# Conditioned sequence network with a selective scan: state groups of four and two banks alternating over tile boundaries, and another order in the softmax layer

## What was changed

In the Mamba layer the order of the states now differs by tile, so that groups in banks 0 to 3 and in banks 4 and 5 alternate over the boundaries of tiles as well. The middle tiles have six groups each; one group of four is cut into a pair in its low two banks at the end of tile 1 and a pair in its high two at the start of tile 2. The inflow of a tile's first group is made one group ahead, as for every other group. The product dt*u for the next tile, its transposes, its copy and the end of the tile before come one or two states earlier.

In the softmax layer the raw scores of lane 1 alternate with the value projections, lane 1's heads are copied, turned and divided by halves, the layer norms of both lanes are taken before either is normalised, eight warm products stand before the turning of the normed rows, and both lanes are turned before either is projected.

```diff
+ENDS = ((FOUR, 0, 4), (TWO, 4, 2), (FOUR, 6, 4), (TWO, 10, 2), (FOUR, 12, 4))
+TILE_GROUPS = (ENDS,
+               ((TWO, 4, 2), (FOUR, 0, 4), (TWO, 10, 2), (FOUR, 6, 4), (TWO, 12, 2), (LOW, 14, 2)),
+               ((HIGH, 12, 2), (TWO, 14, 2), (FOUR, 0, 4), (TWO, 4, 2), (FOUR, 6, 4), (TWO, 10, 2)),
+               ENDS)
+SHARES = {FOUR: (FOUR, LOW, HIGH), TWO: (TWO,), LOW: (FOUR, LOW), HIGH: (FOUR, HIGH)}
...
+def scanned_first(g):
+    earlier = [i for i in range(g) if GROUPS[i][1] in SHARES[GROUPS[g][1]]]
+    return first_state(earlier[-1] + 1) if earlier else 0
...
@@ make_inflow @@
-            before = {0: N * (m - 1) + 16, 1: N * (m - 1) + 12, 2: N * m + 4, 3: N * m + 6, 4: N * m + 10}[i]
-            if before > 0:
-                pe.wait_ge(state_ready, before)
+            if scanned_first(g) > 0:
+                pe.wait_ge(state_ready, scanned_first(g))
@@ tensor_program, loop over states @@
-                if n in (0, 4, 6, 10):
-                    make_inflow(m, group_of(n) + 1)
+                for g in group_at(s):
+                    if g + 1 < len(GROUPS):
+                        make_inflow(g + 1)
...
-                    if n == 10:
+                    if n == 9:
                         turn_dtu(m + 1)
-                    if m > 0 and n == 14:
+                    if m > 0 and n == 12:
                         turn_y(m - 1)
...
-            if m + 1 < MT:
-                make_inflow(m + 1, 0)
@@ gpsimd_program @@
-                if m + 1 < MT and j == 3:
+                if m + 1 < MT and j == 2:
                     make_dtu(pool, m + 1)
@@ scalar_program @@
+                    if n == 12:
+                        copy_dtu(m + 1)
                     if n == 13:
-                        copy_dtu(m + 1)
                         make_skip(m + 1)
@@ vector_program @@
-            if 0 < m < MT - 1:
-                finish_y(m - 1)
+                if 0 < m < MT - 1 and n == 14:
+                    finish_y(m - 1)
@@ tensor_softmax @@
         for p in LANES:
+            raw_scores(pe, 1, p)
             project_rows(pe, by_row(value_slot[p]), feats[p], w_vo[:, :, 0, :], v_done[p])
-        raw_scores(pe, 1, 0)
+        raw_scores(pe, 1, 2)
         for p in LANES:
             wait(pe, v_ready[p], l)
         turn_max(pe, 0)
-        for g in range(1, GROUPS_OF_HEADS):
-            raw_scores(pe, 1, g)
+        raw_scores(pe, 1, 3)
...
-        turn_heads(pe, 1)
+        pe.wait_ge(yh_begun, 1)
+        turn_heads(pe, 1, 0)
+        wait(pe, yh_ready[1], 0)
+        turn_heads(pe, 1, 1)
+        stay_warm(pe, upper(bank_b[0]), ident, 8)
         for p in LANES:
             turn_normed_y(pe, l, p)
+        for p in LANES:
             project_h(pe, l, p)
@@ scalar_softmax @@
-        act.activation(y_heads[1], by_group(head_slot), ACT.Copy)
+        act.activation(y_heads[1][:, 2:4, :], by_group(head_slot)[:, 2:4, :], ACT.Copy)
@@ vector_end, l == 1 @@
             for p in LANES:
-                divide_heads(dve, p)
+                for half in range(2):
+                    divide_heads(dve, p, half)
                 wait(dve, y_ready[p], l)
                 row_stats(dve, p, y[p], y_stats[p])
+            for p in LANES:
                 row_norm(dve, p, l, y[p], y_rstd[p], y_normed[p])
@@ vector_softmax @@
-        values(0)
-        values(1)
-        maxima(1, 0)
+        for p in LANES:
+            maxima(1, p)
+            values(p)
+        maxima(1, 2)
         shift_query(0)
-        for g in range(1, GROUPS_OF_HEADS):
-            maxima(1, g)
+        maxima(1, 3)
         shift_query(1)
@@ copy_heads @@
+        wait(dve, pv_done[1], 0, 2)
+        dve.tensor_copy(y_heads[1][:, 0:2, :], by_group(head_slot)[:, 0:2, :]).then_inc(yh_begun, 1)
```

More of the change, by code:

```diff
@@ L351, in attention_layers @@
     yh_ready, yh_turned, y_inverted = signals("yh_ready"), signals("yh_turned"), signals("y_inverted")
+    yh_begun = sem("yh_begun")
     def turn_rows(pe, target, source, done):
@@ L533, in weigh_values, with turn_heads @@
         last.then_inc(pv_done[p].sem, 1)
-    def turn_heads(pe, p):
-        wait(pe, yh_ready[p], 0)
+    def turn_heads(pe, p, half):
         for t in range(TT):
-            for g in range(SH // HG):
-                last = pe.transpose(turn_slot[p][:, (t * 4 + g) * P:(t * 4 + g + 1) * P],
-                                    y_heads[p][:, g, t * P:(t + 1) * P], ident[:])
+            for i in range(2):
+                at = ((half * TT + t) * 2 + i) * P
+                last = pe.transpose(turn_slot[p][:, at:at + P], y_heads[p][:, 2 * half + i, t * P:(t + 1) * P], ident[:])
         last.then_inc(yh_turned[p].sem, 1)
@@ L588, in tensor_softmax @@
                 if p == 1 and g + 1 == GROUPS_OF_HEADS:
-                    turn_heads(pe, 0)
+                    for half in range(2):
+                        turn_heads(pe, 0, half)
                 weigh_values(pe, p, g)
-        turn_heads(pe, 1)
+        pe.wait_ge(yh_begun, 1)
[3 more added lines that the diff above has]
+        stay_warm(pe, upper(bank_b[0]), ident, 8)
         for p in LANES:
             turn_normed_y(pe, l, p)
+        for p in LANES:
             project_h(pe, l, p)
@@ L675, in scalar_softmax @@
         wait(act, pv_done[1], 0, GROUPS_OF_HEADS)
-        act.activation(y_heads[1], by_group(head_slot), ACT.Copy).then_inc(yh_ready[1].sem, 1)
+        act.activation(y_heads[1][:, 2:4, :], by_group(head_slot)[:, 2:4, :], ACT.Copy).then_inc(yh_ready[1].sem, 1)
         act.activation(warm[:], keep.eps[:], ACT.Silu)
@@ L931, in copy_heads, with divide_heads @@
         dve.tensor_copy(y_heads[0], by_group(head_slot)).then_inc(yh_ready[0].sem, 1)
[L933 to L940, removed]
+        wait(dve, pv_done[1], 0, 2)
+        dve.tensor_copy(y_heads[1][:, 0:2, :], by_group(head_slot)[:, 0:2, :]).then_inc(yh_begun, 1)
+    def divide_heads(dve, p, half):
+        wait(dve, yh_turned[p], 0, half + 1)
+        n = TT * SH // 2
+        got = upper(turn_slot[p]) if half else turn_slot[p][:, 0:512]
+        got = got.rearrange("p (n e) -> p n e", e=VW)
+        rsum = y_rsum[p][:, half * n:(half + 1) * n]
+        dve.reciprocal(rsum, got[:, :, DH:DH + 1].rearrange("p n e -> p (n e)")).then_inc(y_inverted[p].sem, 1)
+        wait(dve, y_inverted[p], 0, half + 1)
+        ins = dve.tensor_tensor(y[p][:, :, half * P:(half + 1) * P].rearrange("p t (h e) -> p t h e", e=DH),
+                                got[:, :, 0:DH].rearrange("p (t h) e -> p t h e", t=TT),
+                                rsum.rearrange("p (t h) -> p t h", t=TT).unsqueeze(3).broadcast_to([P, TT, SH // 2, DH]), ALU.mult)
+        if half == 1:
+            ins.then_inc(y_ready[p].sem, 1)
     def sync_program(sp):
@@ L1085, in attention_layers, with first_state @@
     return x_turned, (sync_program, gpsimd_program, tensor_program, scalar_program, vector_program)
-GROUPS = ((0, 4), (4, 2), (6, 4), (10, 2), (12, 4))
-FOURS, TWOS = (0, 2, 4), (1, 3)
+FOUR, TWO, LOW, HIGH = "four banks", "two banks", "low half of the four", "high half of the four"
+ENDS = ((FOUR, 0, 4), (TWO, 4, 2), (FOUR, 6, 4), (TWO, 10, 2), (FOUR, 12, 4))
[3 more added lines that the diff above has]
+               ENDS)
+GROUPS = [(m,) + group for m in range(MT) for group in TILE_GROUPS[m]]
+SPREADS = ((0, 4), (4, 2), (6, 4), (10, 2), (12, 4), (12, 2), (14, 2))
+SHARES = {FOUR: (FOUR, LOW, HIGH), TWO: (TWO,), LOW: (FOUR, LOW), HIGH: (FOUR, HIGH)}
+def first_state(g):
+    return sum(count for _, _, _, count in GROUPS[0:g])
+def scanned_first(g):
+    earlier = [i for i in range(g) if GROUPS[i][1] in SHARES[GROUPS[g][1]]]
+    return first_state(earlier[-1] + 1) if earlier else 0
+STATES = [(g, GROUPS[g][2] + j) for g in range(len(GROUPS)) for j in range(GROUPS[g][3])]
 PAIRS = N // 2
@@ L1125, in mamba @@
     m_warm = sb("m_warm", [P, TT])
-    spread = [cut("w0" if i < 4 else "y", BLOCKS, QUARTER * 4 if count == 4 else 2 * QUARTER * 2)
-              for i, (_, count) in enumerate(GROUPS)]
+    spread = [cut("w0" if i < 4 else "y", BLOCKS, P) if i < 5 else sb(f"spread{i}", [P, BLOCKS, P]) for i in range(len(SPREADS))]
     decay = [cut("w2", BT) for _ in range(ND)]
@@ L1174, in block_columns, with place_of, inflow_view, group_at @@
         return view.rearrange("p (t k) -> p t k", k=BLOCKS)[:, :, k]
[L1176 to L1182, removed]
+    def place_of(g):
+        place = GROUPS[g][1]
+        return {FOUR: fours, TWO: twos, LOW: fours[:, 0:2 * BT], HIGH: fours[:, 2 * BT:4 * BT]}[place]
+    def inflow_view(s):
+        g, n = STATES[s]
+        return place_of(g).rearrange("p (t j) -> p t j", j=GROUPS[g][3])[:, :, s - first_state(g)]
+    def group_at(s):
+        return [g for g in range(len(GROUPS)) if first_state(g) == s]
     def spread_b(eng, i):
-        first, count = GROUPS[i]
+        first, count = SPREADS[i]
         if count == 4:
@@ L1205, in lane_columns, with c_pair @@
         return slice(b * T, (b + 1) * T)
+    def c_pair(q):
```

(43 more changed lines are left out.)

## The program it belongs to

```python
# layer 1, softmax attention, 16 heads
q, k = xn @ q_w + q_b, xn @ k_w + k_b            # reshaped to heads
att = jax.nn.softmax(einsum('bnhl,bmhl->bnmh', q, k) + (1.0 - mask) * -1000000.0, axis=2)
y = jnp.einsum('bnmh,bmhl->bnhl', att, v).reshape(Bx, Tx, Dx)
h = layer_norm(y, sb_norm_w, sb_norm_b) * (1.0 + scale) + shift
x = x + jax.nn.silu(h) @ out_w + out_b
# layer 3, Mamba: DI = 512 channels, N = 16 states
def step(h, inp):
    dt_t, B_t, C_t, u_t = inp
    dA = jnp.exp(dt_t[:, :, None] * A)
    h = h * dA + (dt_t * u_t)[:, :, None] * B_t[:, None, :]
    y = jnp.einsum('bdn,bn->bd', h, C_t)
    return (h, y)
y = y + u * D_param
y = y * jax.nn.silu(z)
x = x + gate * (y @ out_proj_w.T)
```

## Baseline

| | us |
|---|---|
| median of 3 runs | 281.28 |
| runs | 280.1, 281.28, 295.96 |
| profiled execution | 283.43 |
| span of its slowest core | 281.9 |
| spans of the 8 cores | 276.9 to 281.9 |

### Profiler output for the unedited kernel

How to read it: one execution, slowest core, us unless ns; L and a number is a source line. 1 busy time by engine, 2 the same in 40 slices (tenths; PEclk the granted TensorE clock), 3 DMA queues, 4 the chain that set the end, 5 groups by cost and what they waited for, 6 DMA issues and landing times.

```text
span 281.9 us, 5282 instructions; the slowest of 8 cores (276.9 to 281.9 us)
## 1 busy us (share of the span) xinstructions
PE 224.6 (80%) x1826; PEld 171.9 (61%) x1826; DVE 184.3 (65%) x314; ACT 132.2 (47%) x218; POOL 113.2 (40%) x118
## 2 busy tenths in 40 slices
PE   7697749898669894879889898849696778678984
PEld 7474737766456452658759743438565767566873
DVE  3139883488873106368787293199788688969972
ACT  2506421744004875145342456796738358367500
POOL 4334021230000001212021161659977968998950
PEclk9799977999966998699999999888899799799999
DMA  5999999700000000000000000691000000000002
GB/s 113 105 198 247 277 292 272 254 2 3 0 0 0 2 2 0 0 2 0 1 2 1 0 2 5 194 337 69 3 0 2 1 0 2 1 2 2 0 2 74
DMA packets 9145, 17.42 MB, mean 62 GB/s; under 512 B 1744, under 2 KB 3792, under 8 KB 9120
## 3 DMA queue, kind: packets, MB, share of 16 engines
q1 hardware_dynamic: 8448, 17.01, 22.7%
q10 hardware_dynamic: 672, 0.09, 0.2%
HBM read 16.54 MB, written 0.56 MB: 61 GB/s over the span
## 4 chain that ended last, share of the span: by engine, by line
PE 39%; DVE 19%; issue 13%; POOL 11%; ACT 9%; DMA 6%; DVEq 2%; SPq 1%; POOLq 0%; ACTq 0%
POOL store_emb_w L1251 8%; PE psum L490 6%; PE psum L364 6%; DMA row_vectors<-given_rows 6%; DVE store_linear L1557 5%; PE psum L1264 4%; ACT store_w L1507 3%; PE psum L1313 3%; PE psum L1329 3%; DVE store_scores L898 3%; PE psum L1362 2%; PE psum L358 2%; PE psum L479 2%; PE psum L147 2%; ACT store_emb_w L673 1%
## 5 line engine op out<-in xcount | busy, mean ns | idle before, releaser
L1557 DVE TENSOR_TENSOR_SCAN store_linear<-store_w,psum 128x512 f32<-128x512 f32 x60 | 68.1, 1200 | 15.8 <-ACT store_w L1507 8.4
L1251 POOL TENSOR_TENSOR store_emb_w<-store_linear,store_scores 128x1024 f32<-128x1024 f32 x30 | 70.1, 2362 | 13.0 <-DVE store_linear L1557 11.7
L1507 ACT ACTIVATE store_w<-store_emb_w,decay_rate 128x510 f32<-128x510 f32 x64 | 43.5, 715 | 15.6 <-DVE store_linear L1557 15.6
L736 POOL TENSOR_TENSOR rstd<-mean_var,eps 128x2 f32<-128x2 f32 x14 | 2.8, 197 | 105.7 <-DVE mean_var L703 105.7
L1329 PE MATMUL psum<-ident,store_emb_w 128*128 128x128 f32 x240 | 34.7, 293 | 5.3 <-POOL store_emb_w L1251 5.3
L1329 PEld LDWEIGHTS psum<-ident,store_emb_w 128*128 128x128 f32 x240 | 28.8, 151 | 10.2 <-issue 8.9
L1313 PE MATMUL psum<-store_w,store_emb_w 32*128 32x128 f32 (+1 forms) x384 | 20.1, 305 | 8.6 <-DVE store_linear L1557 7.7
L490 PE MATMUL psum<-store_scores 32*128 32x256 f32 x256 | 20.8, 447 | 6.3 <-DVE store_scores L898 4.4
L1313 PEld LDWEIGHTS psum<-store_w,store_emb_w 32*128 32x128 f32 (+1 forms) x384 | 17.4, 206 | 12.2 <-issue 11.8
L364 PE MATMUL psum<-store_w,store_feats 128*128 128x256 f32 x96 | 22.7, 394 | 0.2 <-DMA store_w<-given_w 0.2
L673 ACT ACTIVATE store_emb_w<-psum 128x1024 f32<-128x1024 f32 x12 | 11.9, 1022 | 21.2 <-PE psum L490 21.2
(11 more groups left out here) (173 smaller groups left out, 383.6 us busy)
## 6 DMA issues: line engine op xcount, KB each, us to landing
store_scores<-c_rows SPq DMA_DIRECT2D x8, 512.0 KB, 10.9
store_emb_w<-given_emb_w SPq DMA_DIRECT2D x3, 1024.0 KB, 17.9
store_emb_w<-given_emb_w SPq DMA_DIRECT2D x1, 1536.0 KB, 20.9
store_w<-given_w SPq DMA_DIRECT2D x2, 512.0 KB, 12.7
in_w<-given_in_proj SPq DMA_DIRECT2D x1, 1024.0 KB, 17.5
store_w<-given_w SPq DMA_DIRECT2D x1, 1024.0 KB, 11.4
row_vectors<-given_rows SPq DMA_DIRECT2D x2, 384.0 KB, 13.7
x_rows<-given_x SPq DMA_DIRECT2D x2, 256.0 KB, 3.4
```

The costliest lines, as they stand in the source:

```text
L1251: pool.tensor_tensor(seen[q % NS][:], state[q % NH][:], c_rep[:, 2 * j:2 * j + 2, :], ALU.mult)\
L1507: act.activation(by_element(decay[s % ND][:])[:, :, 1:T], by_element(dt[m % 2][:])[:, :, 1:T], ACT.Exp, scale=keep.decay_rate[:, s:s + 1]) ...
L1557: dve.tensor_tensor_scan(state[s // 2 % NH][:, n % 2, :], decay[s % ND][:], inflow_view(i, n), 0.0, ALU.mult, ALU.add).then_inc(state_read ...
```

## On the chip

New time over old: 0.9647, so faster.

The changed kernel takes 271.75 us in the median of 4 runs (270.73 to 281.48), the kernel before 281.95, the median of 4. The ratio is 0.9647, with a 95% interval of 0.9569 to 0.9726: 10.0 us faster, more than the 8.3 us that was forecast, and inside the range. The profiled execution took 270.73 us; its slowest core has a span of 269.2 us.

A forecast was written before the change was run, and what follows sets the result against it. The prediction took GpSimd to become the bound of the Mamba scans; 281.3 - 6 (scans) - 2 (softmax tail) - 0.5 (alternation) gave about 273 us, forecast as 273.0 with a range of 269.5 to 277.5.

The forecast's parts named there:

- About 6 us of the 9.05 us of waits are won in the scans: Mamba scans: refilling banks scanned one group earlier and starting dt*u earlier win about 6 of 9.05 us of tile-boundary waits.
- GpSimd becomes the bound: Mamba scans: GpSimd's work, near 20 us per tile, becomes the limit, where a tile took 23.0 to 23.7 us.
- The softmax layer's term: Softmax layer: about 2 us off the serial tail, plus perhaps 0.5 us from alternating maxima and values.
- The alternation of raw scores and value projections: Softmax layer: alternating maxima and values closes gaps of VectorE worth perhaps 0.5 us.
- The tail: Softmax layer's end: turning both lanes first and keeping TensorE warm saves about 2 us; later norm of lane 0 returns part.
- The way to a slower kernel: Mamba decays stall for what the boundary saved, lane 0's later norm costs 1 us: 282 us; within 2% had 0.22.

## Afterwards

### Why the prediction was right in its total, and where its steps missed

The prediction was 273.0 us, in a range of 269.5 to 277.5; the kernel took 271.75, a ratio of 0.9647 (0.9569 to 0.9726).

**The main cause.** The two parts of the change add, as far as wide intervals tell: with the Mamba part alone the ratio was 0.979 (0.963 to 0.9949), with the softmax part alone 0.9852 (0.9686 to 1.0017), and their product is 0.9645. In the Mamba layer the stage of the scans fell from 87.5 to 81.5 us. The larger part of that comes from making the next tile's dt*u, turning it and copying it one or two states earlier: with that move alone, in the old order of groups, the stage took 82.6 us and the kernel's ratio was 0.9663 (0.9602 to 0.9725), beside the same softmax part. In the kernel before, ScalarE waited up to 3.95 us for the turned dt*u with the decays behind it, and VectorE 4.58 us for decays and for a held-up product; these waits of VectorE are gone. The new order of groups alone, without the moves, gives 3.5 us (84.0).

**"About 6 us of the 9.05 us of waits are won in the scans": right in size (6.05), wrong in what wins it, and the size has luck in it.** The step said that the refill of the four banks at the tile boundary and the late dt*u both go, and stressed the first. Putting the old order of groups back cost 0.8 us in the medians (82.3 against 81.5), at a higher granted clock (0.98 against 0.94); on cores with the clock at 0.96 the old order took 82.1 to 83.9 us, with the earlier dt*u alone or with all moves, and the new order 80.5 to 80.6. In that run all refill waits were back, 1.78, 1.58 and 1.58 us, while the 4.58 us behind the late dt*u stayed away. The new order of groups does take the refill waits away, as said; what was missed is that another wait grows. ScalarE comes to the copy of the finished tile's y, waits 3.84 us for TensorE to add the last pair (2.18 before), and keeps the next decays behind it: VectorE then waits 1.52 and 0.61 us in the tile behind the first boundary and 0.93 and 0.61 behind the second. Against 4.93 us of refill that went, 3.67 stand there now, where the kernel before had 0.97 at the same scans. The two halves overlap: the new order alone gives 3.5 us, the moves alone 5.2, both 6.05. The sum also left out TensorE's clock: on cores where it was 0.92 over the scans in both, the stage went from 87.5 to 82.4 us, 5.1 us, and the rest came with the 0.94 of the changed kernel.

**"GpSimd becomes the bound": wrong.** It was drawn from 2.36 us for each product and near 20 us of work in a tile, against 23.0 to 23.7 us that a tile took. By these figures three tiles would win 9 to 11 us, all of the 9.05, so the 6 us do not follow from them. After the change a tile takes 21.97 us (from 204.19 to 226.16 on VectorE). GpSimd is busy for 76.5 to 78.1 of the 81.5 us, yet with the product halved to 1.27 us the stage took 81.8 us, and at one clock 0 to 0.5 us less than with the whole. The stage is VectorE's own 76.3 us of work and 5.1 us of waits, 3.67 of them behind the copy of y. At the second boundary the chain that leads to this copy is TensorE's own work without a gap, from 207.8 to 223.0 us, with the granted clock at 0.57 for 4 us of it; at the first it begins with a product of GpSimd. That the place of the copy holds the stage is read from these waits and was not tried.

**The softmax layer's term was mis-sized: 2.5 us forecast, 5.4 measured in the layer and 1.8 given back in the next.** The alternation of raw scores and value projections was put at 0.5 us and won 3.4 (30.3 to 26.9), and 2.5 to 2.8 in the medians of the other six profiles of the same code. Before, VectorE's pauses there summed to about 2.5 us and the wait for the last turned maxima to 2.2, and TensorE, after pauses of 2.25 and 1.50 us, took 3.8 us for 32 score matmuls, where 16 had taken 1.15 just before; alternated, each group of 16 up to the last maxima took 1.15 us, and the pauses between the maxima of lane 1 are gone. The tail (from the first division of heads to the last norm) was put at 2 us and won 0.9, with another 1.1 between. Together with the next layer the tail won nothing in this profile (51.7 us before and after), while in the six other profiles with the same softmax code the two took 49.3 to 50.3 us, 1.3 to 2.3 less than before, near the 2 us of the forecast. Turning both lanes before either is projected worked as said: the two projections stand as one group. The warm products matter for this: without them the tail and the next layer took 52.4 to 52.9 us on all eight cores, with them 49.0 to 49.9 on 32 of 56 and 51.1 to 52.9 on the others; on the whole kernel one run without them (273.32 us) shows no difference. The 16 matmuls of the two projections took 5.68 us without and 3.69 with, where the granted clock was 0.60 and 1.00, that is, half of 2.4 GHz for most of the stretch or none of it. In the profiled run of the changed kernel the clock fell all the same in the next layer (0.67 over 5.2 us), and with it goes the 1.8 us that was given back. The Trainium skill ("TensorE: Matmul & The Clock Gate", What's actually happening) has the throttled state as the default, which activity releases; these two runs agree, as TensorE idled 2.86 us before the turning without the products and 1.06 with them. The gap alone does not decide: on one core of the changed kernel it was 1.06 us as well, and the projections took 5.23 us.

**The way to a slower kernel** (in-order waits moved ahead stall the decays) is close to what came, the wait behind the copy of y; but that copy was not moved, it kept its place and what stood before it got shorter. It costs 3.67 us over all tiles, less than the 9.5 us of waits that went.

**What stays open.** With GpSimd's product halved, the old groups took 85.5 us, longer than with the whole product (82.3). At the three boundaries TensorE idled 1.89, 2.49 and 2.50 us and then refilled at a granted clock of 0.55, 0.63 and 0.77, in 3.85, 3.39 and 2.88 us, not at 1.00 in 2.27. That is 3.3 us in sum, close to the 3.2 us; that the clock is the cause was not tried, by keeping TensorE busy in these gaps for one. Nor was the copy of y moved later, which would show how much of the last 3.67 us can be had. Why the granted clock over the scans differs between kernels (0.92 before, 0.94 to 0.98 after) is open too, and with it how much of the moves' gain goes through it.

### What to carry to other kernels

When a wait stands at a boundary, list the waits of a whole period by what released them and ask which in-order queue comes next to the front once the first is gone: here 4.93 us of refill went and the waits behind a copy grew from 0.97 to 3.67 us. Undo each half of a double change in turn, since two halves can each give more than half of the gain (3.5 and 5.2 of 6.05 us). Compare stages at the same granted clock: the medians put the order of groups at 0.8 us, cores at one clock at 1.5 or more. A busy engine near its period is not yet the bound: halving its work (2.36 to 1.27 us) settled it in one run.

### What was not expected of the hardware

Less work on one engine made a kernel slower: with GpSimd's products at 1.27 us TensorE finished early, idled for 1.9 to 2.5 us, and came back at the lower clock, and the stage of the scans went from 82.3 to 85.5 us. The stage of the scans followed the granted clock closely: with the same Mamba code, cores at 0.92, 0.94 and 0.96 took 82.4, 81.5 and 80.6 us. And eight products that compute nothing, 1.95 us of TensorE in its idle time, went with up to 3.0 us less over the layer's tail and the next layer, some 50 us: on 32 of 56 cores, and not in the changed kernel's own profile, where it was 0.7 us.
